# Decays of one channel group in SBUF, and other ages for PSUM places, in a selective scan

### What does this kernel compute?

```python
def _selective_scan(xc, delta, A, Bm, Cm):
    dA = jnp.exp(delta[..., None] * A)
    dBx = delta[..., None] * Bm[:, :, None, :] * xc[..., None]
    h0 = jnp.zeros((xc.shape[0], xc.shape[2], A.shape[1]), xc.dtype)

    def step(h, inp):
        dA_t, dBx_t, c_t = inp
        h = dA_t * h + dBx_t
        y = jnp.einsum('bdn,bn->bd', h, c_t)
        return (h, y)
    ...
x = x + _L0_attn_ref(_layernorm(x, axis=-1), ...)      # the selective scan
x = x + _L0_xattn_ref(_layernorm(x, axis=-1), ctx_1024, ctx_1024, ...)
x = x + _L0_ffn_ref(_layernorm(x, axis=-1), ...)
```

### Which lines change?

The decays of the fourth channel group go to an SBUF buffer of their own, `c_da`, and are read from there by the scan. Group 1 is then alone in its PSUM bank, and groups 0 and 2 share the other. The wait before each decay names the scan that freed its place: 2 scans back for groups 0 and 2, 4 back for groups 1 and 3.

```diff
+        c_da = ar.take(CHUNK)
...
+        DA_AGE = (2, 4, 2, 4)
+
+        def decay(g):
+
+            return c_da if g == DG - 1 else psum[:, DA + g % DA_BANKS, :]
+
...
-                        wait_apart(act, c_scan_ok, c * (STATE * DG) + (n * DG + g + 1 + DG - DA_BANKS), ld_a, A_SET)
-                        nc.scalar.activation(psum[:, DA + g % DA_BANKS, :], c_delta[:, c % 2, g * CHUNK:(g + 1) * CHUNK], ACT.Exp,
+                        wait_apart(act, c_scan_ok, c * (STATE * DG) + (n * DG + g + 1 + DG - DA_AGE[g]), ld_a, A_SET)
+                        nc.scalar.activation(decay(g), c_delta[:, c % 2, g * CHUNK:(g + 1) * CHUNK], ACT.Exp,
                                              scale=a_neg[:, g, n:n + 1]).then_inc(c_da_ok, 1)
...
-                nc.vector.tensor_tensor_scan(c_h[:, n % HSLOTS, g, :], psum[:, DA + g % DA_BANKS, :],
+                nc.vector.tensor_tensor_scan(c_h[:, n % HSLOTS, g, :], decay(g),
                                              c_dbx[:, n % 2, g * CHUNK:(g + 1) * CHUNK],
```

### What did one profiled run look like?

How to read it: one execution, slowest core, us unless ns; L and a number is a source line. 1 busy time by engine, 2 the same in 40 slices (tenths; PEclk the granted TensorE clock), 3 DMA queues, 4 the chain that set the end, 5 groups by cost and what they waited for, 6 DMA issues and landing times.

```text
span 2193.8 us, 39167 instructions
## 1 busy us (share of the span) xinstructions
PE 1862.0 (85%) x9016; PEld 1278.5 (58%) x9016; DVE 1681.2 (77%) x3756; ACT 1190.9 (54%) x2140; POOL 1225.1 (56%) x905
## 2 busy tenths in 40 slices
PE   6994589898989899897998988898999999999600
PEld 2331346565555556565777765565888888888500
DVE  5887899998999899996579875444666666666588
ACT  3577587786777777774668664331333333333200
POOL 0000798887879787782105777765555555555400
PEclk9997799999999999999999889999999999999855
DMA  3335413122131312224993235224777668566587
GB/s 129 138 130 205 135 50 104 61 86 97 47 99 49 97 44 102 71 75 136 340 339 115 99 108 180 99 87 143 238 201 220 200 205 238 161 164 165 172 335 272
DMA packets 176861, 325.63 MB, mean 148 GB/s; under 512 B 22690, under 2 KB 130212, under 8 KB 165668
## 3 DMA queue, kind: packets, MB, share of 16 engines
q1 hardware_dynamic: 97476, 168.14, 24.0%
q10 hardware_dynamic: 51552, 78.65, 12.5%
q0 software_dynamic: 27648, 76.58, 9.4%
HBM read 173.61 MB, written 149.69 MB: 147 GB/s over the span
## 4 chain that ended last, share of the span: by engine, by line
PE 59%; DVE 19%; issue 8%; ACT 7%; DMA 4%; DVEq 1%; ACTq 1%; POOL 0%; SPq 0%; POOLq 0%
PE psum L1332 13%; DVE arena L1488 8%; PE psum L1343 6%; PE psum L1084 6%; PE psum L1051 5%; PE psum L1268 4%; PE psum L1323 3%; DMA arena<-d_outs 3%; PE psum L992 3%; PE psum L1281 2%; PE psum L995 2%; DVE arena L1505 2%; ACT arena L757 2%; PE psum L1100 2%; PE psum L1186 2%
## 5 line engine op out<-in xcount | busy, mean ns | idle before, releaser
L1488 DVE TENSOR_TENSOR_SCAN arena<-psum,arena 128x512 f32<-128x512 f32 x512 | 622.1, 1267 | 35.9 <-ACT psum L784 28.9
L629 POOL TENSOR_TENSOR arena<-arena 128x2048 f32<-128x2048 f32 x128 | 580.5, 4535 | 0.1
L667 POOL DMA_INDIRECT d_outs<-arena x320 | 306.8, 959 | 240.0 <-DVE arena L1830 130.7
L784 ACT ACTIVATE psum<-arena,a_neg 128x512 f32 (+1 forms) x512 | 350.5, 689 | 127.4 <-DVE arena L1488 123.8
L1051 PEld LDWEIGHTS psum<-s_ident,arena 128*128 128x128 f32 x2048 | 243.5, 145 | 301.3 <-ACT arena L757 113.3
L1084 PE MATMUL psum<-arena,s_ident 128*128 128x512 f32 x768 | 406.2, 612 | 0.0
L1051 PE MATMUL psum<-s_ident,arena 128*128 128x128 f32 x2048 | 312.7, 284 | 70.3 <-ACT arena L757 52.9
L1332 PE MATMUL psum<-arena 128*128 x1280 | 331.8, 382 | 0.8 <-DMA arena<-in_experts 0.8
L660 POOL DMA_INDIRECT d_rows<-arena,s_ct x256 | 249.9, 976 | 93.0 <-issue 76.1
L757 ACT ACTIVATE arena<-psum,s_ct 128x512 f32<-128x512 f32 x384 | 259.3, 676 | 47.3 <-PE psum L1051 35.1
L1822 DVE TENSOR_TENSOR arena<-arena,psum 128x128 f32<-128x128 f32 x320 | 92.2, 288 | 182.4 <-ACT arena L928 182.4
(11 more groups left out here) (208 smaller groups left out, 2802.4 us busy)
## 6 DMA issues: line engine op xcount, KB each, us to landing
d_rows<-arena SPq DMA_DIRECT2D x40, 1056.0 KB, 12.1
arena<-d_rows ACTq DMA_DIRECT2D x320, 132.0 KB
arena<-d_bc SPq DMA_DIRECT2D x128, 256.0 KB, 3.2
arena<-d_outs ACTq DMA_DIRECT2D x32, 1024.0 KB, 7.1
arena<-in_experts SPq DMA_DIRECT2D x128, 192.0 KB
arena<-d_delta SPq DMA_DIRECT2D x9, 1024.0 KB, 4.9
arena<-d_xc SPq DMA_DIRECT2D x9, 1024.0 KB, 8.0
arena<-d_sz SPq DMA_DIRECT2D x9, 1024.0 KB, 6.8
```

The costliest lines, as they stand in the source:

```text
L629: nc.gpsimd.tensor_tensor(c_dbx[:, n % 2, :].rearrange("p (g t) -> p g t", g=DG), c_u[:, c % 2, :].rearrange("p (g t) -> p g t", g=DG), b, ...
L667: pool.indirect_dma_start(d_outs, bass.IndirectOffsetOnAxis(ap=e_idx[b], axis=0), e_o[b], None).then_inc(e_st[b], 16)
L784: nc.scalar.activation(psum[:, DA + g % DA_BANKS, :], c_delta[:, c % 2, g * CHUNK:(g + 1) * CHUNK], ACT.Exp, scale=a_neg[:, g, n:n + 1]).t ...
L1488: nc.vector.tensor_tensor_scan(c_h[:, n % HSLOTS, g, :], psum[:, DA + g % DA_BANKS, :], c_dbx[:, n % 2, g * CHUNK:(g + 1) * CHUNK], c_carr ...
```

### What were the times without the change?

| | |
|---|---|
| median of 3 runs | 2197.52 us |
| profiled execution: time, span | 2195.67 us, 2193.8 us |
| scan stage | about 232 to 1005 us of the span |
| busy in 804 to 900 us (one chunk): PE, DVE, ACT, POOL | 88.25, 90.80, 71.36, 77.99 us |
| scans (VectorE) | 512, 1267 ns each |
| decays (ScalarE) | 512, 689 ns each; idle before them 127.4 us, 123.8 until a scan ended |
| products (GpSimd) | 128, 4535 ns each |
| idle before GpSimd's column copy, 325 to 900 us | 106.2 us, 100.3 until a scan ended |

### What was expected?

VectorE was taken as the scan stage's fullest engine, with GpSimd's product and the fourth scan becoming serial. About 8.3 us per chunk, 66 over eight, added to 2197.5 gave about 2264 us, range 2215 to 2305.

### What happened to the run time?

Slower: a run takes 1.8% more time than it did.

The changed kernel takes 2231.74 us, the median of 6 runs (2228.40 to 2237.19), against 2195.57 us of the kernel before (now 6 runs, 2188.93 to 2197.63): 1.0176 times as long, 95% interval 1.0159 to 1.0194, or 36.2 us more.

What follows compares the result with a forecast made beforehand.

Steps and rivals of the forecast that it cites:

- the wait would be seen at all: Scan stage: a fourth-group scan reading both operands from SBUF waits until GpSimd's overlapping operation is over.
- product and scan would become serial: GpSimd's next product can't start before the fourth scan ends: about 0.55 to 0.7 us more per state.
- The wait of one scan: Fourth group's scan would begin at 861.25 while GpSimd's product runs to 861.97, and wait for its end.
- how much a chunk grows: Scan stage: 10 x 0.55 + 4 x 1.2, less 2 absorbed, about 8.3 us per chunk, 66 over eight.
- ten rounds at 0.55 us: Some ten plain states of a chunk, without gates, output adds or bubbles, each grow by 0.55 us.
- four with an input step: Four states of a chunk where another GpSimd product of 1.27 us follows: about 1.2 us more each.
- 2 us absorbed: Taken off each chunk's growth; states with gates, output adds or bubbles were said to absorb the added time.
- looser ages: VectorE's 28.9 us of waits for ScalarE's decays: 10 to 20 us of gain, as two ages stay at 2.
- the absorbed time: ScalarE's waits counted as already part of it, so their gain was not subtracted separately from the 66 us.
- TensorE, forecast only to idle more: TensorE, 88 of 96 us busy per chunk, would only idle more.

### Why was the prediction right in direction and too high?

The main cause of the 36 us is that the fourth group's scan now takes both operands from SBUF, and such a scan, when it comes due while GpSimd's product runs, which reads SBUF too, waits for the product. Before, product and fourth scan overlapped by some 0.7 us in a round without other work; now they follow each other, and the next product waits for that scan. Four measurements show it: 105 of the 128 scans from SBUF ended 1.07 to 1.10 us after the product in which they came due; these scans take 1849 ns on average where 1260 is their length with GpSimd out of the way; with the product halved the scans are back at 1260 ns and the changed kernel takes 2184.3 us, against 2188.9 us of the kernel before with the same halved product; and with the second group's decays in SBUF in place of the fourth's, so that the scan is due early in the product, the scans take 4494 ns and the kernel 2576 us.

- That the wait would be seen at all was read from one place in the trace of before, a 128x256 operation with two SBUF inputs that took 0.84 us instead of 0.42 beside a GpSimd operation. It carried over to scans. The page "SBUF — State Buffer" of the Trainium skill, in "SBUF: two separate sides", says that VectorE operations with two SBUF inputs and GpSimd operations that read SBUF lock each other out for a whole instruction. By that rule the scan would end one scan length after the product, and the trace agrees to 0.18 us: the scan ends 1.08 us after the product and takes 1.26 by itself.
- That product and scan would become serial, at 0.55 to 0.7 us more a round, held for the rounds that took 5.36 us before: they take 5.9. The wait of one scan was sized well too: the waits recorded inside the scans come to 236.7 - 128 x 1.260 = 75.4 us, 0.59 us a scan.
- What was mis-sized is by how much a chunk grows: 8.3 us were forecast, 4.64 measured. The forecast had ten rounds at 0.55 us, four with an input step of GpSimd for the next chunk at 1.2, and 2 us absorbed, a figure given without a row. The four rounds with an input step grew by 0.88 us each, 3.5 in place of 4.8. The other twelve grew by 1.1 us in all, in place of 5.5 - 2 = 3.5: nine of them by 3.2, since several had been longer than 5.36 us already (those of states 6 and 10 went from 6.04 to 5.9), while the three at the turn of the chunk became 2.03 us shorter. On VectorE it looks like this: of the 75.4 us of waits, 75.4 - 43.3 = 32 did not lengthen the stage, where 2 us a chunk, 16 in all, had been taken off. So the forecast was 66 us and the measured cost 36.2 (41.5 in the profiled executions). Why the turn of the chunk became shorter was not tested; the looser ages are not the reason, as without them those three rounds take 21.42 us, after 21.78 with them and 23.81 before the change.
- The step that failed is that looser ages (a decay of groups 1 and 3 may wait for the scan four places back in place of two) would give back 10 to 20 us of VectorE's 28.9 us of waits for decays. With all ages put back to 2 and the decays left in SBUF, the kernel took 2231.6 us, no more than with the looser ages. With the halved product the changed kernel still waited 29.5 us for decays, and the kernel before, with the same product, 31.2. The waits come from the order of ScalarE's program and not, as far as the traces show, from a place in use: in the kernel before, 14.7 of the 28.9 us are for decays that stand behind a copy of an output tile that waited for TensorE, the rest for decays behind the scaling of a turned state that started late (10.1 us of it for a reason that the profile does not show), and at none of the 42 waits had ScalarE stood idle for a scan just ahead of the decay. In the changed kernel the waits fell to 0.5 us, and with the old ages to 15.7, with no difference in the time: a wait ahead of the fourth scan shortens that scan's own wait for GpSimd. ScalarE did stand idle 123.8 us for scans in the kernel before, but at decays that VectorE was not waiting for. What VectorE's waits became is a part of the absorbed time, as the prediction's sum had them, and this miss did not move its total.
- TensorE, forecast only to idle more, did: 689 us busy of a stage of 817, after 699 of 774.

### What carries over to other kernels?

Before an operand moves from PSUM to SBUF, see which VectorE operations then have two SBUF inputs, and what GpSimd reads at the moment when they are due: the cost is nearly the rest of the GpSimd operation. Here 0.70 us of it were left when the scan came due and a round grew by 0.53 (5.89 us after 5.36); with the second group's decays in SBUF 3.69 us were left and it grew by 3.52 (8.88). A wait that the profile puts down to a producer is not always one for the producer's buffer; look at what stands ahead of the producing instruction in its engine's own program before giving it more room. And a round grows only by what a new wait adds beyond the slack it already has, so add up the rounds as they are, and not the shortest one many times.

### What did the runs show of the hardware that was not expected?

A scan held up by GpSimd is recorded from the time at which it is due (one began at 895.74 us in the record, 0.70 before the product's end, and took 1.78 us where 1.26 is its length), so the wait shows up as busy time and longer duration and not as idle time: VectorE's busy time rose by 71.4 us with no work added. When the product ended with a scan of VectorE waiting and another GpSimd operation queued behind the product, the scan went first: all 32 such operations of the scan stage took 2.18 to 2.21 us and ended 1.06 to 1.08 us after the scan, where they take 1276 ns with the product out of the way. The change-over is quick: the scans that waited end 1.07 to 1.10 us after the product's recorded end, nearly 0.2 us less than a scan takes.
